# A linear attention with a three-tap convolution: where biases, taps and projections stand in the loop

## What was changed

Four things move. The 16 biases of GpSimd were in groups of 8, 4 and 4, the later ones behind the left taps of the first two windows; now 14 stand ahead of all left taps and 2 behind those of window 0. For the first three windows (LATE = 3) the right taps of the two halves, which both stood in VectorE's step hi+2, stand in steps hi+2 and hi+3. The projections of tiles 0 to 8 come one step later, those of 9 to 15 partly so, and the loop has 21 steps in place of 22. For the last two windows ScalarE makes only the middle taps, both halves in step hi; the left taps of them are no longer made on ScalarE and added on GpSimd, but computed and added in one instruction each on VectorE, in step hi+1, followed there by the right taps.

```diff
--- before.py
+++ after.py
@@ -1856,7 +1856,8 @@
     PH = P // HD
     N = P + PH
     WINDOWS = [(0, 4), (4, 8), (8, 12), (12, 14), (14, 16)]
-    DUE = [7, 8, 9, 10, 11, 12, 13, 14, 15, 16, 16, 17, 17, 18, 19, 20]
+    LATE = 3
+    DUE = [8, 9, 10, 11, 12, 13, 14, 15, 16, 16, 17, 17, 18, 18, 19, 19]
     STEPS = DUE[-1] + 2
     with ExitStack() as cx:
         def sb(name, shape):
@@ -1966,8 +1967,11 @@
             def middle(i, lo, hi, j):
                 c0, c1 = lo * P, hi * P
                 a.wait_ge(s["ot"], hi)
-                a.activation(yt[:, j, c0:c1], ot[:, j, c0 + 1:c1 + 1], ACT.Identity, bias=tap_bias[:, j:j + 1],
-                             scale=tap1[:, j:j + 1])
+                m = a.activation(yt[:, j, c0:c1], ot[:, j, c0 + 1:c1 + 1], ACT.Identity, bias=tap_bias[:, j:j + 1],
+                                 scale=tap1[:, j:j + 1])
+                if i >= LATE:
+                    m.then_inc(s["mid"], 1)
+                    return
                 if i > 0:
                     a.wait_ge(s["left"], 2 * i + j - 1)
                 a.activation(lt[:, j, 0:c1 - c0], ot[:, j, c0:c1], ACT.Copy, scale=tap[:, j, 0:1]).then_inc(s["mid"], 1)
@@ -1984,7 +1988,7 @@
                     out(n - 1)
                 for i, (lo, hi) in enumerate(WINDOWS):
                     for j in range(2):
-                        if n == hi + j:
+                        if n == (hi + j if i < LATE else hi):
                             middle(i, lo, hi, j)
                 for k, some in enumerate((slice(0, 7), slice(7, TM))):
                     if n == 1 + k:
@@ -2002,12 +2006,12 @@
                     g.tensor_tensor(yt[:, j, lo * P:hi * P], yt[:, j, lo * P:hi * P], lt[:, j, 0:(hi - lo) * P], ALU.add)\
                      .then_inc(s["left"], 1)
 
-            for n in range(8):
+            for n in range(T - 2):
                 biased(n)
-            for i, (lo, hi) in enumerate(WINDOWS):
+            for i, (lo, hi) in enumerate(WINDOWS[:LATE]):
                 left(i, lo, hi)
-                if i < 2:
-                    for n in range(8 + 4 * i, 12 + 4 * i):
+                if i == 0:
+                    for n in range(T - 2, T):
                         biased(n)
 
         @block.vector
@@ -2023,13 +2027,18 @@
                                 ps_n[p][:, :, 0:P].rearrange("p j (h d) -> p j h d", d=HD),
                                 rz[p][:, :, :].unsqueeze(3).to_broadcast([P, 2, PH, HD]), ALU.mult).then_inc(s["o"], 1)
 
-            def right(i, lo, hi):
+            def left(i, lo, hi, j):
+                c0, c1 = lo * P, hi * P
+                v.wait_ge(s["mid"], 2 * i + j + 1)
+                v.scalar_tensor_tensor(yt[:, j, c0:c1], ot[:, j, c0:c1], tap[:, j, 0:1], yt[:, j, c0:c1],
+                                       ALU.mult, ALU.add).then_inc(s["left"], 1)
+
+            def right(i, lo, hi, j):
+                c0, c1 = lo * P, hi * P
                 v.wait_ge(s["ot"], min(hi + 1, T))
-                for j in range(2):
-                    c0, c1 = lo * P, hi * P
-                    v.wait_ge(s["left"], 2 * i + j + 1)
-                    v.scalar_tensor_tensor(yt[:, j, c0:c1], ot[:, j, c0 + 2:c1 + 2], tap[:, j, 2:3], yt[:, j, c0:c1],
-                                           ALU.mult, ALU.add).then_inc(s["conv"], 1)
+                v.wait_ge(s["left"], 2 * i + j + 1)
+                v.scalar_tensor_tensor(yt[:, j, c0:c1], ot[:, j, c0 + 2:c1 + 2], tap[:, j, 2:3], yt[:, j, c0:c1],
+                                       ALU.mult, ALU.add).then_inc(s["conv"], 1)
 
             def add(k):
                 v.wait_ge(s["prod"], k + 1)
@@ -2093,8 +2102,12 @@
                         statistics(k)
                 folded(n)
                 for i, (lo, hi) in enumerate(WINDOWS):
-                    if n == hi + 2:
-                        right(i, lo, hi)
+                    for j in range(2):
+                        if i >= LATE and n == hi + 1:
+                            left(i, lo, hi, j)
+                    for j in range(2):
+                        if n == (hi + 2 + j if i < LATE else hi + 1):
+                            right(i, lo, hi, j)
             v.wait_ge(s["st"], T)
```

## What the kernel has to compute

```python
z = 1.0 / (jnp.einsum('bhnd,bhd->bhn', q, k.sum(axis=2)) + EPS)
out = jnp.einsum('bhnd,bhde,bhn->bhne', q, kv, z)
out = jnp.transpose(out, (0, 2, 1, 3)).reshape(B, N, C)
xp = jnp.pad(out, ((0, 0), (1, 1), (0, 0)))
conv = xp[:, 0:N, :] * w_dwc[:, 0] + xp[:, 1:N + 1, :] * w_dwc[:, 1] + xp[:, 2:N + 2, :] * w_dwc[:, 2] + b_dwc
out = out + conv
return jnp.einsum('bnc,oc->bno', out, w_proj) + b_proj      # then x = x + this
```

## Where the time went without the edit

| | |
|---|---|
| time, median of 3 runs | 1841.15 us (1840.74 to 1841.27) |
| the profiled execution: its own time | 1841.82 us |
| the profiled execution: its span | 1840.0 us |
| TensorE busy, share of the span | 1685.0 us, 92% |
| VectorE busy | 1580.1 us, 86% |
| ScalarE busy | 1381.9 us, 75% |
| GpSimd busy | 324.6 us, 18% |
| mean granted TensorE clock | 0.972 |
| the block of the change, in the trace | about 1561 to 1616 us |

### One profiled run, no edit

How to read it: one execution, slowest core, us unless ns; L and a number is a source line. 1 busy time by engine, 2 the same in 40 slices (tenths; PEclk the granted TensorE clock), 3 DMA queues, 4 the chain that set the end, 5 groups by cost and what they waited for, 6 DMA issues and landing times. The chain is left out here.

```text
span 1840.0 us, 38826 instructions
## 1 busy us (share of the span) xinstructions
PE 1685.0 (92%) x15155; PEld 697.6 (38%) x15155; DVE 1580.1 (86%) x2295; ACT 1381.9 (75%) x2671; POOL 324.6 (18%) x592
## 2 busy tenths in 40 slices
PE   5899989999999999998999999999989998879993
PEld 3542222332332233222322222222225554657872
DVE  6798999989989998987899999999957887678877
ACT  3528979889889988997899999899985664634553
POOL 4801011211121112101101001001004444400002
PEclk9899999999999999999999999999999999889995
DMA  4000000000000000200000000000002000000001
GB/s 134 1 1 1 2 1 1 2 1 2 2 1 2 2 1 2 93 2 1 1 2 1 2 2 2 1 1 2 2 2 81 1 1 1 1 1 1 1 1 46
DMA packets 12450, 18.64 MB, mean 10 GB/s; under 512 B 1840, under 2 KB 10544, under 8 KB 12016
## 3 DMA queue, kind: packets, MB, share of 16 engines
q1 hardware_dynamic: 11568, 14.79, 2.5%
q10 hardware_dynamic: 704, 1.38, 0.2%
HBM read 14.07 MB, written 2.10 MB: 9 GB/s over the span
## 5 line engine op out<-in xcount | busy, mean ns | idle before, releaser
L935 DVE TENSOR_REDUCE mxp<-ps_m 128x2 f32<-128x1024 f32 (+1 forms) x960 | 1089.5, 1187 | 94.9 <-PE ps_m L712 93.7
L861 ACT ACTIVATE work<-ps_s 128x512 f32<-128x512 f32 x1856 | 1010.5, 598 | 136.2 <-PE ps_s L725 87.1
L739 PE MATMUL ps_av<-work,vst 128*32 128x256 f32 x7424 | 596.8, 393 | 11.7 <-ACT avs L868 11.0
L725 PE MATMUL ps_s<-qb,k_stack 50*128 50x512 f16 x1856 | 365.6, 383 | 31.8 <-ACT work L861 25.6
L712 PE MATMUL ps_m<-k_stack,qa 48*128 48x512 f16 (+1 forms) x2048 | 371.2, 360 | 6.5 <-DVE mxp L935 3.3
L739 PEld LDWEIGHTS ps_av<-work,vst 128*32 128x32 f32 x7424 | 147.4, 108 | 347.3 <-ACT work L861 258.8
L725 PEld LDWEIGHTS ps_s<-qb,k_stack 50*128 50x128 f16 x1856 | 109.6, 93 | 425.2 <-ACT work L861 408.6
L712 PEld LDWEIGHTS ps_m<-k_stack,qa 48*128 48x128 f16 x2048 | 105.2, 94 | 44.1 <-DVE mxp L935 33.0
L570 POOL TENSOR_SCALAR mtmp<-negm 128x16 f32<-128x16 f32 x32 | 8.2, 255 | 532.4 <-DVE negm L940 532.2
L1477 PE MATMUL pbank<-k_stack,pxh 128*128 128x512 f16 x128 | 48.6, 380 | 5.9 <-ACT pscaled L1623 3.3
L2389 DVE TENSOR_TENSOR opl<-ops_p,oph 128x512 f16<-128x512 f32 x64 | 36.0, 585 | 20.3 <-ACT oph L2305 20.3
(11 more groups left out here) (410 smaller groups left out, 2114.3 us busy)
## 6 DMA issues: line engine op xcount, KB each, us to landing
x_res<-in_x SPq DMA_DIRECT2D x4, 512.0 KB, 8.4
w_experts<-in_w_experts SPq DMA_DIRECT2D x1, 2048.0 KB, 7.8
out<-x_res SPq DMA_DIRECT2D x8, 256.0 KB, 2.1
v_rows<-in_ctx_c SPq DMA_DIRECT2D x1, 1664.0 KB, 12.2
work<-in_ctx_t SPq DMA_DIRECT2D x1, 1456.0 KB, 15.6
ctx_n<-in_ctx_n SPq DMA_DIRECT2D x1, 1248.0 KB, 7.6
w_qkv<-in_w_qkv ACTq DMA_DIRECT2D x1, 768.0 KB, 8.7
w_qkv<-in_w_qkv SPq DMA_DIRECT2D x1, 768.0 KB, 4.2
```

Of the source, the lines that this page charges most:

```text
L725: pe.matmul(ps_s[:, banks[e], :], STACKS[part(n)][rows, pair, keys], qb[n % 2][rows, j, :, :], start=True, stop=True).then_inc(s["sc"], 1)
L739: m = pe.matmul(ps_av[32 * h:32 * h + 32, cols], vst[n % 2][:, t, h, :], pbuf[(tau[n] + t) % 2][:, h, cols], start=(t == 0 and half == 0), ...
L861: a.activation(pbuf[g % 2][:, h, :], ps_s[:, b, :], ACT.Exp, scale=factor).then_inc(s["exp"], 1)
L935: v.tensor_reduce(dst, src, AX.X, ALU.max).then_inc(s["mred"], 1)
```

## Timing with the edit

About level: a run takes 0.32% less time than it did.

| | before | after |
|---|---|---|
| time, median | 1841.16 us (10 runs) | 1835.45 us (10 runs) |
| lowest to highest | 1840.71 to 1842.51 | 1834.22 to 1837.05 |
| span of the profiled execution | 1840.0 us | 1832.4 us |
| mean granted TensorE clock | 0.972 | 0.975 |

The ratio of after to before is 0.9968, 95% interval 0.9960 to 0.9975: 5.7 us faster. That is clear of the noise and more than the 0.2% that the prediction held for a little less likely than no change.

What follows compares the result with a forecast made beforehand. TensorE should set the pace in the loop, stopping for VectorE's right taps; VectorE sets the end. 1841.15 - 7.0 + 3.2 + 0.3 = 1837.65, rounded up to 1837.8 us, range 1835.3 to 1841.3.

Steps and rivals of the forecast that it cites:

- the 0.2%: Whole kernel: faster by over 0.2% (below 1837.5 us) had chance 0.45, within 0.2% 0.50, slower by over 0.2% 0.05.
- the block: The 55 us of the span, from 1561 to 1616, in which the change acts.
- The clock falls behind two of the stops, and would hold without them: TensorE idles 1.90 and 2.01 us at window heads; its clock then falls, to 0.50 for 5 us in the first case.
- The stops shrink to a few tenths: TensorE's idle times of 1.90 and 2.01 us, waiting for VectorE's right taps at window heads, shrink to a few tenths.
- The middle gives back about 7 us: Loop from tile 6's shares to tile 15's: 26.3 us, 9 steps of 2.9, becomes 19.1 to 19.5, about 7 back.
- The tail costs 3.2 us: VectorE from the multiply at 1606.39 to the last statistics at 1616.24: 3.4 us more work, less about 0.2 of waits.
- The biases at the front cost 0.3 us there: GpSimd's biases run beside a stretch where VectorE has gaps; 0.3 us allowed for their contention.
- One right tap in each of two steps, and the projections a step later, together take the stops away: At window heads, both edits shrink TensorE's idle 1.90 and 2.01 us to a few tenths, and the clock should hold.

## Looking back

### Why the prediction was right or wrong

The forecast was 1837.8 us, with no change by over 0.2% held slightly likelier than a gain; measured were 1835.45 us against 1841.16, ratio 0.9968 (0.9960 to 0.9975). The direction of the sum was right, its size too small (3.4 us forecast, 5.7 measured), and so the side of the 0.2% wrong. The time lies 0.15 us above the lower end of the range of 1835.3 to 1841.3.

**The main cause of the gain is the later place of the projections in TensorE's stream.** With that one list changed and nothing else the kernel took 1835.4 us, ratio 0.9968 (0.9956 to 0.9980), where the whole change had 0.9968 too. The totals tell this only to about 2 us; in the traces the block gains 4.0 us by the list alone and 4.6 by the whole change. Before, the first projection of a window waited for the right taps ahead of the transposes and products that VectorE needs for its next shares, so TensorE stood still for 1.90, 2.01 and 2.13 us and the next step started late; behind the first two the clock was at half (0.50 for 5 us, 0.55 for 3.5). One step later the taps are made, and the next tile's work comes first. Of the 5.8 us by which the list shortens the middle, 3.8 is what holding the clock up gives by itself.

- *The clock falls behind two of the stops, and would hold without them.* Right. With idle products put into the stops and every wait kept, the middle of the loop shrank from 26.28 to 22.44 us at a granted clock of 1.00, and the kernel took 1836.34 us against 1840.35. So 3.84 us of the middle are the clock. (In the tail the clock did not hold, as said below.) The Trainium skill, page "TensorE: Matmul & The Clock Gate", section "What's actually happening", puts it that "the default state is throttled, and activity releases the throttle"; the trace agrees, as activity without use was enough for 1.00 in place of 0.81. The kernel with the later projections alone had a middle of 20.50 us at the same clock; the 1.94 us between them are what is left for the stops themselves, by one execution of each.

- *The stops shrink to a few tenths.* Only the first did, to 0.22 us; the second and third were still 1.00 us each, and the clock held all the same.

- *The middle gives back about 7 us: steps with a right tap take 2.3, the others 2.0 to 2.1.* This is the step that failed, by its size: the middle gave 8.20 (26.28 to 18.08). The sum behind the 7 was loose to begin with: of the nine steps five have a tap, which at these prices makes 19.5 to 19.9 us, or 6.4 to 6.8 given back. Measured, the five took 9.32 us in place of 11.5, and the four others, 2.07 or 2.31 each, 8.76 in place of 8.0 to 8.4. The larger part of the miss is in the first two steps with a tap: each was priced with an addition and statistics of 0.8 us, but no tile is projected by then, and they took 1.84 and 1.28, 3.12 together in place of 4.6. The smaller part is the tap itself. I had priced it at 0.9, half of a pair of 1.87 us in the kernel before; that pair was 0.735 and 1.214, and a tap that is not held up takes 0.73, so the other three steps took 2.06 or 2.07. In the pair both taps ran among GpSimd's additions of the bias, of 0.72 us: the first was not held up, and an addition took 1.22 instead; the second was. The move of the biases, which I had only booked as a cost, is in part what made the low price hold: with it undone the second tap of window 0 took 1.28 us and that of window 1 1.17, and the middle 19.50 against 18.54. The Trainium skill, page "SBUF — State Buffer", section "SBUF: two separate sides", calls the port pair that VectorE and GpSimd share an exclusive lock, which counts also for a VectorE operation with two SBUF inputs against a GpSimd one that reads SBUF. The taps are such operations, and the trace agrees: where a tap and an addition meet, one of the two is longer by about half a microsecond, the tap (1.17 to 1.30 us in place of 0.73) or the addition (1.17 to 1.23 in place of 0.72).

- *The tail costs 3.2 us.* It cost 3.60 (9.85 to 13.45). The order of VectorE's additional work was right; not foreseen was a stretch from 1600.3 to 1603.8 at a clock of 0.52, within which VectorE waited 0.85 us for a projection; in the 4 us ahead of it TensorE had waited 0.60, 1.00 and 0.79 us. With the left taps back on ScalarE and GpSimd the tail was 1.66 us shorter, 11.79, at a clock of 1.00, the middle 18.54, and the totals could not be told apart (ratio 0.9968 for both). The later projections alone made a tail of 11.36.

- *The biases at the front cost 0.3 us there.* They cost nothing: 18.65 and 18.64 us, though GpSimd worked 12.55 us in that stretch in place of 8.26.

- *One right tap in each of two steps, and the projections a step later, together take the stops away.* The forecast gave the two no prices of their own, and the split turned out not to be needed. Without the later projections it made the kernel slower, 1844.74 us, ratio 1.0021 (1.0012 to 1.0030), with stops of 2.6 to 3.5 us. On top of the later projections it takes 1.0 us from the middle (20.50 to 19.50) and adds 1.1 to the tail (11.36 to 12.47).

Inside the block the sum would have been 3.5 us (7.0 - 3.2 - 0.3) and was 4.6 (8.20 - 3.60 - 0.0). The other 1.1 us of the 5.7 lies outside the block, in code that did not change. The two traces differ by 3.0 us there, partly by stretches of half clock that one has and the other has not. Whether the block's end leaves the clock of the next one in a better state was not settled: behind it the granted clock was 0.74 against 0.62, but ahead of the block, where nothing can have changed, it also differed, 0.91 against 0.83.

The middle in the six kernels, each by one execution: 26.28 as it was, 22.44 with the clock held up, 20.50 with the projections later in place of that, 19.50 with the split too, 18.54 with the biases at the front, 18.08 with the left taps on VectorE. The tail, in the same order: 9.85, 9.85, 11.36, 12.47, 11.79, 13.45. The shortest block is thus the one with all but the left taps on VectorE, 49.1 us against 50.2 of the whole change; the total times (1834.33 and 1835.45, each beside other runs of the kernel before) do not resolve it.

### What to carry to other kernels

In an engine that works in order, look at what stands behind a waiting instruction: one list of numbers that set the projections a step later was worth as much, to within about 2 us of 1835, as all four parts together, and splitting the work that it waited for, without moving it, made things worse. Price an instruction by its single durations, not by half of a pair, when another engine may have been in the way during one of them; and price each step by what stands in it, as the first steps of a loop often lack a part of the later ones. Products of no use, put into the stops, tell within one run about how much of a stretch is the clock.

### What the runs showed of the hardware

- Idleness of TensorE and its clock: in the kernel before it had waited 1.06 us, worked 0.44, waited 1.90, and ran at 0.50 from then on for 5 us; a stop of 2.13 us two windows later was followed by a projection at full pace (1.13 us). With the projections later it waited 1.06, ran three groups (0.44, 0.38 and 0.63 us), waited 1.85, and stayed at 1.00. In the kernel with the split alone a stop of 3.37 us was followed by a projection at full pace (1.13 us), and one of 2.59 by one at half (2.08). The length of the last wait alone does not tell.
- A VectorE operation of 128x512 with two inputs in SBUF: 0.73 to 0.74 us by itself. A GpSimd addition of 128x256 with both inputs in SBUF: 0.72. Where the two meet they take turns: the tap that found an addition under way with 0.6 us to go took 1.17 and ended 0.55 us after it; the tap that found one with 0.14 to go took 0.73, and it was the next addition that took 1.23.
- Executions of one and the same kernel differ by 2.8 us of 1835 (the kernel after, 10 runs) and by 3.2 us (the kernel before, 27 runs beside the experiments); the kernel with the split alone had five runs between 1841.2 and 1842.2 and six between 1844.7 and 1847.4. What divides them was not looked into.
